# The first tiles of a third stage read and rescaled while the second stage still runs

## What was changed

While the second stage runs, SyncE already issues the loads of the first two h tiles (step 24) and of the first four row tiles of x (step 32), once what is there has been used; the buffers of the third stage are placed anew so that these tiles lie where the second stage is done by then. The zeroing of the block-diagonal keys (kbd) moves on GpSimd behind the thirteenth part of the ternary weights, their four copies and the scaled bias on VectorE into steps 36 to 41. GpSimd makes the six tap matrices (tapd) in slots 1310 to 1580 of the third stage instead of at its start. ScalarE and TensorE no longer wait for b_done at the start of the stage: ScalarE waits for the scale of h ahead of SHIFT, and for b_done only ahead of QT. X1 of the first group moves to slots -4 and -2, ahead of SHIFT. The last step of the second stage multiplies gate and up in two halves, the first released when the first half of its up product is there.

```diff
+            for half in range(2) if n == NH - 1 else (slice(0, 2),):
+                V.wait_ge(up_mm, n + (1 if half != 0 else 0))
+                if half == 0:
+                    V.wait_ge(mean_mm, 2)
+                ins = ve.scalar_tensor_tensor(out=h_r[:, n % HR, :].rearrange("p (a t) -> p a t", a=2)[:, half],
+                                              in0=up_pair(n)[:, half], scalar=us[:, i:i + 1],
...
+            ins.then_inc(h_done, 1)
...
+            if n == BIAS_AT:
+                V.wait_ge(const_c_loaded, NCONST_C)
+                ve.tensor_scalar(bq_s[:, :], bq_sb[:, :], INV_SQRT_HD, None, ALU.mult).then_inc(kd_copied, 1)
+            if KEYS_AT <= n < KEYS_AT + HPC:
+                V.wait_ge(edges_done, 1)
+                h = n - KEYS_AT
+                rows = slice(h * HD, (h + 1) * HD)
+                ins = ve.tensor_copy(kbd[rows, :, :, (h % 2) * TXT:(h % 2 + 1) * TXT],
+                                     kT[rows, :, :].rearrange("p m (b k) -> p b m k", b=NB))
...
+            if part == KEYS_AFTER:
+                G.wait_ge(wd_rounded, KC)
+                gp.memset(kbd[:, :, :, :], 0.0).then_inc(edges_done, 1)
...
+            if n == HIN_AT:
+                S.wait_ge(xq_step, 2 * XQ_STEPS)
+                for r in range(HR):
+                    S.wait_ge(h_stored[r], 16 * ((2 * NI - 1 - r) // HR + 1))
+                for tile in range(2):
+                    load_tile(tile)
+            if n == X2_AT:
+                S.wait_ge(xq_step, 2 * XQ_STEPS * NB)
+                load_x(0)
+                load_x(1)
...
+    FIRST = -4
+    TAPS_AT, TAPS_EVERY = 1310, 54
...
+    MOVED1 = {(X1, 0): (-4, -2)}
...
     def vector_C():
-        ve.tensor_scalar(bq_s[:, :], bq_sb[:, :], INV_SQRT_HD, None, ALU.mult).then_inc(kd_copied, 1)
-        V.wait_ge(edges_done, 1)
-        for h in range(HPC):
...
-        ins.then_inc(kd_copied, 1)
...
     def scalar_C():
-        A.wait_ge(b_done, 1)
-
         def attention(q):
             for g, i, t in at1(q, SHIFT):
+                A.wait_ge(hscale_step, 4)
                 A.wait_ge(hin_loaded[i], 16 * (g + 1))
...
             for g, i, t in at1(q, QT):
+                A.wait_ge(b_done, 1)
...
     def tensor_C():
-        T.wait_ge(b_done, 1)
-
...
     def gpsimd_C():
         G.wait_ge(b_done, 1)
-        gp.memset(kbd[:, :, :, :], 0.0).then_inc(edges_done, 1)
-        gp.memset(h1[:, :, 0:2], 0.0)
-        for j, c in enumerate(PE_TAPS):
-            for k in range(3):
-                ins = gp.tensor_scalar(tapd[:, j, k, :], ident[:, :], cw_sb[:, c, k:k + 1], None, ALU.mult)
...
+        def tap_weights(q):
+            if q == TAPS_AT:
+                gp.memset(h1[:, :, 0:2], 0.0)
+            n, r = divmod(q - TAPS_AT, TAPS_EVERY)
+            if r == 0 and 0 <= n < 3 * len(PE_TAPS):
...
     def sync_C():
         S.wait_ge(b_done, 1)
...
             for g, i, t in at1(q, X2LOAD):
-                load_x(g)
+                if g >= 2:
+                    load_x(g)
...
-        for t in range(2):
-            load_tile(t)
```

More of the change, by code:

```diff
@@ L99, in flamingo @@
     wsum = sb("wsum", [P, 2])
+    bq_s = sb("bq_scaled", [P, KC])
     ln1_scale = sb("ln1_scale", [P, NT])
@@ L926, in flamingo @@
     NH = NB * NI
+    INV_SQRT_HD = 1.0 / float(HD) ** 0.5
     TERN_AT = 2
@@ L934, in flamingo @@
     DOWN_EVERY = 9
+    HIN_AT, X2_AT = 24, 32
+    KEYS_AFTER, BIAS_AT, KEYS_AT = 12, 36, 38
     DOWN_STORED, DOWN_TURNED = 16 * KC, 16 * (KC + NI)
@@ L998, in vector_B @@
             V.wait_ge(silu_done, n + 1)
-            V.wait_ge(up_mm, n + 1)
             V.wait_ge(h_stored[n % HR], 16 * (n // HR))
             V.wait_ge(a_done, 1)
-            ve.scalar_tensor_tensor(out=h_r[:, n % HR, :], in0=up_pair(n), scalar=us[:, i:i + 1],
-                                    in1=silu_r[:, n % 2, :].rearrange("p (a t) -> p a t", a=2), op0=ALU.mult,
-                                    op1=ALU.mult).then_inc(h_done, 1)
+            for half in range(2) if n == NH - 1 else (slice(0, 2),):
[4 more added lines that the diff above has]
+                                              in0=up_pair(n)[:, half], scalar=us[:, i:i + 1],
+                                              in1=silu_r[:, n % 2, :].rearrange("p (a t) -> p a t", a=2)[:, half],
+                                              op0=ALU.mult, op1=ALU.mult)
+            ins.then_inc(h_done, 1)
             V.wait_ge(h_done, 2 * n + 1)
@@ L1021, in vector_B @@
                 ve.tensor_scalar(bo_row[:, :], bo_row[:, :], tg[:, 1:2], None, ALU.mult).then_inc(mask_done, 1)
+            if n == BIAS_AT:
[7 more added lines that the diff above has]
+                                     kT[rows, :, :].rearrange("p m (b k) -> p b m k", b=NB))
+                if h == HPC - 1:
+                    ins.then_inc(kd_copied, 1)
             if n == DOWN_EVERY * (KC - 1) + 4:
@@ L1126, in up @@
             mm = product(up_pair(n), wuT, n, half)
+            if n == NH - 1 and half == 0:
+                mm.then_inc(mean_mm, 1)
             if half == 1:
@@ L1162, in gpsimd_B, with load_tile, load_x @@
             gp.tensor_scalar(row, row, MAGIC + 1.0, MAGIC - 1.0, ALU.min, ALU.max).then_inc(tern_clipped, 1)
+            if part == KEYS_AFTER:
+                G.wait_ge(wd_rounded, KC)
+                gp.memset(kbd[:, :, :, :], 0.0).then_inc(edges_done, 1)
+    def load_tile(t):
+        S.wait_ge(hq_done, t - 1)
+        cols = slice(t % TPB * P, (t % TPB + 1) * P)
+        sp.dma_start(hin[:, t % 2], h_dram[t // TPB][:, :, cols]).then_inc(hin_loaded[t % 2], 16)
+    def load_x(g):
+        S.wait_ge(ln3_done, TPG * (g + 1 - GR))
+        S.wait_ge(x3_stored[g % GR], 16 * TPG * (g // GR))
+        rows = x[g * GRP:(g + 1) * GRP, :].rearrange("(i p) d -> p i d", p=P)
+        sp.dma_start(x2[:, g % GR * TPG:(g % GR + 1) * TPG, :], rows).then_inc(x2_loaded[g % GR], 16)
     def sync_B():
@@ L1237, in flamingo @@
     rstds = sb("rstds", [P, 2, NT], stack=cc, side="right")
-    bq_s = sb("bq_scaled", [P, KC], stack=cc, side="right")
     acc4 = sb("acc_last", [P, HC, NB], stack=cc, side="right")
@@ L1245, in flamingo @@
     pc = ExitStack()
-    hin = sb("hin", [P, 2, NI, P], stack=pc)
-    hq = sb("hq", [P, 2, NI, P], BF16, stack=pc)
     dscb = sb("down_out", [P, 2, D], stack=pc)
@@ L1251, in flamingo @@
     qT = sb("qT", [P, KC, GRP], stack=pc)
+    oT = sb("attn_outT", [P, 2, KC, P], stack=pc)
+    hq = sb("hq", [P, 2, NI, P], BF16, stack=pc)
+    hin = sb("hin", [P, 2, NI, P], stack=pc)
+    st6 = sb("st6", [P, 2, TPG, 6], stack=pc)
+    mx = sb("mx", [P, 2, 3, HEADS], stack=pc)
     X2R = 8
@@ L1254, in flamingo @@
     x2 = sb("x2", [P, X2R, D], stack=pc)
-    kbd = sb("k_diag", [P, NB, KC, 2 * TXT], stack=pc)
     sc = sb("scores", [P, 2, HEADS, TXT], stack=pc)
     pT = sb("probT", [P, 2, PAIRS, P], stack=pc)
-    oT = sb("attn_outT", [P, 2, KC, P], stack=pc)
     x3n = sb("x3n", [P, 2, D], stack=pc)
+    kbd = sb("k_diag", [P, NB, KC, 2 * TXT], stack=pc)
     X3R = 2
     x3q = sb("x3q", [P, X3R, D], BF16, stack=pc)
-    st6 = sb("st6", [P, 2, TPG, 6], stack=pc)
-    mx = sb("mx", [P, 2, 3, HEADS], stack=pc)
     pc.close()
@@ L1302, in flamingo @@
                                                        sem("w2_mm"), sem("out_done"))
-    INV_SQRT_HD = 1.0 / float(HD) ** 0.5
     BY_HEAD = [P, HEADS, TXT]
@@ L1385, in hit, with slots1 @@
                 yield k, i
+    MOVED1 = {(X1, 0): (-4, -2)}
+    def slots1(slots, g):
+        return MOVED1.get((slots, g), slots)
+    placed1 = {}
     def at1(q, slots):
-        for g, i in hit(q, slots, N1, NG):
+        if slots not in placed1:
+            placed1[slots] = {}
+            for g in range(NG):
+                for i, s in enumerate(slots1(slots, g)):
+                    placed1[slots].setdefault(s + g * N1, []).append((g, i))
+        for g, i in placed1[slots].get(q, ()):
             yield g, i, g * TPG + i
@@ L1400, in turns @@
         slots = sorted((s + k * period + off, name, k * len(ss) + i) for name, ss, period, count, off in uses
-                       for i, s in enumerate(ss) for k in range(count))
+                       for k in range(count) for i, s in enumerate(slots1(ss, k) if period == N1 else ss))
         return {(name, n): u + 1 for u, (_, name, n) in enumerate(slots)}
@@ L1465, in vector_C @@
     def vector_C():
-        ve.tensor_scalar(bq_s[:, :], bq_sb[:, :], INV_SQRT_HD, None, ALU.mult).then_inc(kd_copied, 1)
-        V.wait_ge(edges_done, 1)
-        for h in range(HPC):
-            rows = slice(h * HD, (h + 1) * HD)
-            ins = ve.tensor_copy(kbd[rows, :, :, (h % 2) * TXT:(h % 2 + 1) * TXT],
-                                 kT[rows, :, :].rearrange("p m (b k) -> p b m k", b=NB))
-        ins.then_inc(kd_copied, 1)
         steps = [0]
@@ L1670, in last_block @@
             add_rows(f, TPK - 1, LAST_BANK[TPK - 1])
-        for q in range(QEND):
+        for q in range(FIRST, QEND):
             attention(q)
```

(14 more changed lines are left out.)

## The computation

```python
# first layer's feed-forward
xq = act_fake_quant(layernorm(x))
h_raw = silu(xq @ q(w_gate).T) * (xq @ q(w_up).T)          # 4096 x 1408
scale = sigmoid(clip_down) * max(abs(h_raw)) / 127          # over ALL of h_raw
h = clip(round(h_raw / scale), -128, 127) * scale
x = x + tanh(g_ffn[0]) * (h @ q(w_down).T)
# second layer's attention over 64 context rows, 16 heads of 32
q_ = layernorm(x) @ Wq.T + bq
p = softmax(q_ @ k.T / sqrt(32) masked)
x = x + tanh(g_xattn[1]) * ((p @ v) @ Wo.T + bo)
# then the second layer's feed-forward (ternary weights, a depthwise convolution of three taps)
```

## Baseline

| | us |
|---|---|
| median of three runs | 1915.39 |
| profiled execution, its own time | 1913.22 |
| its span | 1911.4 |
| busy: PE / DVE / ACT / POOL | 1578.7 / 1718.4 / 1461.6 / 578.9 |
| mean granted TensorE clock | 0.986 |

### Profiler output for the unedited kernel

The page is one execution under the profiler, slowest core; times in us unless marked ns, Lnnn a source line. Parts: engine busy times, 40 slices in busy tenths (PEclk is TensorE's granted clock), DMA queues, the critical chain, the costliest instruction groups (busy, mean ns, idle before and its releaser), DMA issues.

```text
span 1911.4 us, 24370 instructions
## 1 busy us (share of the span) xinstructions
PE 1578.7 (83%) x9414; PEld 710.9 (37%) x9481; DVE 1718.4 (90%) x2634; ACT 1461.6 (76%) x1076; POOL 578.9 (30%) x469
## 2 busy tenths in 40 slices
PE   7778965698657975787489978999999987999987
PEld 4222211132111321232134435666666652444443
DVE  6999999999999999989789967999999758999997
ACT  4899999999999999999846645545555437887880
POOL 1000000000000000000011126666666644998991
PEclk9999999999999999999989989999999999999998
DMA  5000200020000012100348773333333111122212
GB/s 207 1 22 15 76 12 1 23 76 19 6 1 1 17 39 100 55 12 12 129 160 318 269 198 120 107 107 103 111 116 96 45 56 39 45 78 77 67 56 77
DMA packets 123270, 146.54 MB, mean 77 GB/s; under 512 B 31375, under 2 KB 80655, under 8 KB 122771
## 3 DMA queue, kind: packets, MB, share of 16 engines
q1 hardware_dynamic: 123154, 144.98, 23.0%
HBM read 87.55 MB, written 51.77 MB: 73 GB/s over the span
## 4 chain that ended last, share of the span: by engine, by line
ACT 44%; PE 33%; DVE 13%; POOL 4%; issue 4%; DMA 2%; SPq 0%; DVEq 0%; ACTq 0%; POOLq 0%
ACT unit L595 41%; PE psum L1114 7%; PE psum L1796 5%; PE psum L1830 5%; PE psum L1782 3%; DVE unit L499 2%; POOL h L1971 2%; PE psum L1806 2%; PE psum L1823 2%; PE psum L1853 2%; DVE psum L1562 2%; DVE psum L1567 1%; POOL hidden L1988 1%; PE psum L1815 1%; PE psum L1885 1%
## 5 line engine op out<-in xcount | busy, mean ns | idle before, releaser
L595 ACT ACTIVATE unit<-unit 128x4096 f32<-128x4096 f32 x244 | 857.5, 3613 | 1.0 <-DVE unit L499 0.8
L499 DVE TENSOR_SCALAR unit<-feat_proj,text_proj 128x1024 f32<-128x1024 f32 x976 | 667.8, 747 | 50.5 <-PE psum L747 47.5
L747 PE MATMUL psum<-unit,w_pad 128*32 128x512 f32 x3904 | 470.6, 600 | 222.9 <-ACT unit L595 222.7
L747 PEld LDWEIGHTS psum<-unit,w_pad 128*32 128x32 f32 x3904 | 102.2, 109 | 537.9 <-ACT unit L595 380.9
L1853 PE MATMUL psum<-xq_block,w_q 128*128 128x512 bf16 x489 | 119.7, 385 | 15.8 <-ACT h L1729 11.1
L1971 POOL TENSOR_TENSOR h<-h,arow 128x512 f32<-128x512 f32 x104 | 125.8, 1232 | 19.5 <-ACT h L1729 19.5
L650 PE MATMUL psum<-xnT,W_sb 128*128 128x512 f32 x256 | 123.4, 610 | 1.9 <-ACT xnT L549 1.9
L798 POOL TENSOR_SCALAR rstd<-mv 128x8 f32<-128x8 f32 (+1 forms) x5 | 1.7, 334 | 403.4 <-DVE mv L250 403.4
L1704 ACT ACTIVATE scores<-scores 128x1024 f32<-128x1024 f32 x32 | 33.9, 1059 | 113.9 <-POOL scores L1957 113.9
L1988 POOL TENSOR_TENSOR hidden<-hidden,srow 128x2048 f32<-128x2048 f32 x28 | 114.4, 4084 | 10.0 <-DVE hidden_q L1597 9.7
L1796 PE MATMUL psum<-xnT_c,wq_sb 128*128 128x256 f32 x512 | 115.7, 379 | 1.4 <-ACT xnT_c L1691 1.4
(11 more groups left out here) (263 smaller groups left out, 2688.1 us busy)
## 6 DMA issues: line engine op xcount, KB each, us to landing
h_scratch<-h SPq DMA_DIRECT2D x44, 512.0 KB, 3.3
hin<-h_scratch SPq DMA_DIRECT2D x32, 704.0 KB, 4.7
xin<-in_x SPq DMA_DIRECT2D x8, 1024.0 KB, 6.5
x<-in_x SPq DMA_DIRECT2D x16, 512.0 KB, 3.6
x_scratch<-x SPq DMA_DIRECT2D x32, 256.0 KB, 2.0
x3in<-x_scratch SPq DMA_DIRECT2D x31, 256.0 KB, 4.0
out_rows<-x3in SPq DMA_DIRECT2D x28, 256.0 KB, 2.0
xnT_scratch<-xnT SPq DMA_DIRECT2D x6, 1024.0 KB, 5.7
```

The costliest lines, as they stand in the source:

```text
L499: ins = ve.tensor_scalar(units[:, n % 3, k, :], FP[:, bi % 2, k, :], TP[:, k, n:n + 1], None, ALU.add)
L595: ac.activation(units[:, n % 3], units[:, n % 3], ACT.Tanh).then_inc(unit_tanh, 1)
L747: mm = te.matmul(psum[k * TG:(k + 1) * TG, 3 + 2 * grp + half, :], w_pad[:, k, TG - 1 - tt:2 * TG - 1 - tt], units[:, n % 3, k, half * BAN ...
```

## On the chip

New time over old: 0.9957, so close to no change.

| | before | after |
|---|---|---|
| median of the runs | 1916.45 us (4 runs, 1914.12 to 1918.14) | 1906.83 us (4 runs, 1905.13 to 1908.35) |
| profiled execution: its time, span | 1913.22, 1911.4 us | 1905.13, 1903.3 us |

The ratio is 0.9957, with a 95% interval of 0.9942 to 0.9971: the kernel became faster by about 8 us (8.2 us by the ratio, 5.6 to 11.1 by its interval; the two medians lie 9.6 us apart).

A forecast was written before the change was run, and what follows sets the result against it. The prediction took the third stage's steady part as bound by TensorE and the stage border by latency. Its sum, -6.9 - 2 + about 0.5 = -8.5 us, gave 1906.9 us; it predicted 1906.5 us, range 1903.0 to 1911.5.

The forecast's parts named there:

- 6.9 us earlier: Stage border: with both loads off the path, TensorE starts about 6.9 us earlier, 6.3 us from ScalarE starting at the scale.
- halving the last product of the second stage: End of second stage: halving uses VectorE's 0.92 us wait and hides half of the product's 1.28 us, another 0.6 us.
- the keys and the bias: Stage border, VectorE: the moved keys left only time in which it waited anyway.
- another 1 to 3 us: From TensorE's start to GpSimd's addition, 7.05 us: row already made and shorter TensorE idle time save 1 to 3 us.
- the pipeline fill 8 to 10 us sooner: Third stage: no input left that doesn't come earlier, so its pipeline fills 8 to 10 us sooner, carried to the end.
- The allowance of 0.5 us for tap matrices: GpSimd's steady part: tap matrices cost 1 us at most, through VectorE slowed beside it; about 0.5 us added in the sum.
- The four key copies: Second stage, VectorE: copies of 0.73 us each in steps where it idles 0.92 us, which should be free.
- The slower side: Second-stage loads delay stores and transposed weight reads; tap matrices make TensorE wait in six groups; 6 us each, ending at 1919.5 us.

## Looking back

### Why the prediction was right

The prediction was 1906.5 us, the measured time 1906.83 us. The cause it named is the measured one, but one of its terms was too large, and the whole time hid that.

**Main cause, as forecast.** At the border of the two stages TensorE waited for a chain of single steps. Before, the first h tile was loaded only after the second stage's last semaphore (b_done), 4.9 us, and ScalarE scaled it from 1134.11 on. With the load done early ScalarE starts when the scale is known, at 1128.15 us. The forecast said that TensorE's down projection would start 6.9 us earlier, 0.6 of it from halving the last product of the second stage; counted from the first SiLU of the second stage, ahead of which nothing was changed, it starts 6.78 us earlier (159.50 us after it instead of 166.28). The halved product is about 0.5 of this: counted from the same SiLU it ended at 153.58 us instead of 154.03. With the h loads alone put back, the down projection moved back by 6.17 us (4.8 us of load, the rest mainly the wait for b_done ahead of it), the first query projection by 5.3 of the 7.0 us gained, and the time was 1913.2 us, 0.9996 of the kernel before.

**A second condition that the prediction passed over.** It said that the keys and the bias, moved on VectorE from the border into the second stage, had filled only time in which VectorE waited anyway. That was true before and is not true without the load: VectorE was done with the keys at 1133.91 us, just before the load landed at 1134.0. With the keys and the bias alone put back the first query projection came 4.1 us later and the time was 1911.45 us. The two losses, 5.3 and 4.1 us, add up to more than the 7.0 us gained, as they must where either of two parallel chains can hold the same step. The prediction's sum was not hurt by this, since the change moved both.

**The term that was mis-sized.** For the stretch from the down projection to GpSimd's addition of the first row (the first tile of 128 rows of x) and beyond, the prediction took another 1 to 3 us, put in as 2, and had the pipeline fill 8 to 10 us sooner. The addition did come 1.27 us sooner behind the projection's start (5.78 instead of 7.05 us). But from there to the normalised row it took 4.43 us instead of 3.49, and the first query projection, with which TensorE's dense work starts, gained 7.03 us in all, only 0.25 more than the 6.78 of the start: 0.25 us is what the term of 2 us measured. Two things kept it small. First, the prediction had counted on the shorter idle time of TensorE, but its clock was at 0.50 again in the first matmuls, although it had been idle for 3.89 us instead of 10.22; with 23 matmuls without use around that time it stayed at 1.00 and the row was added 2.33 us earlier. The Trainium skill, in "TensorE: Matmul & The Clock Gate", section "What's actually happening", says that the count of slow matmuls at a kernel's start differs from run to run of the same kernel; in the middle of this one the traces agree: the first 11 held the row back for 4.9 us in the changed kernel and for 3.9 us in a run that had altered nothing ahead of them. Second, VectorE had the clip of the third h tile ahead of the first row's moments (the mean and variance for the layer norm), and that tile's load starts only when the first tile's buffer is free (issued at 1131.25 us, behind the first tile's clip, which ended at 1131.18). With both removed, the first query projection came 2.53 us earlier than in the changed kernel; with the clock alone 1.0 us. So the 2 us existed, and the change didn't reach them.

**The added costs.** The allowance of 0.5 us for tap matrices in the steady part was not needed: from the first query projection to one late output projection of the attention (its start at 1549.60 us before, 1543.31 after) it took 390.77 us before and 390.78 us after. So what was gained at the query projection was still there at that late point of the attention. The four key copies took 0.67 to 0.69 us each, in idle time of VectorE: the 43rd of the second stage's 44 steps started its product 149.30 us after the first SiLU before, 149.39 us after. The slower side that the prediction named (delayed stores and transposed reads in the second stage, waits of TensorE for the tap matrices) did not come about, as the same two pairs of numbers show. Its time of 1919.5 us isn't its own sum either: two times 6 us on 1906.9 us are 1918.9 us.

**Why the whole time fitted all the same.** Between the SiLU and the query projection the change brought 7.0 us, where the sum had 8.9 (6.9 and 2). The measured ratio, 0.9957 with an interval from 0.9942 to 0.9971, says 8.2 us, but also allows 5.6. In the two profiled executions, 1.8 us of the 8.1 arose behind the altered stretch, 1.3 of them because TensorE's clock was low in two groups of its operations near the end before (1.05 us for four, 2.09 us for eight) and not after (0.67 and 1.17 us). That was chance and not the change: from the late output projection to the end the seven traces of the changed kernel and its variants took 360.0 to 362.6 us, and the 361.8 us of the kernel before lie among them. That forecast and measured time lie within 0.4 us is luck too: the terms add up to 8.4 us, or 1907.0 us, from which the prediction went to 1906.5 without a reason, and the median of the kernel before moved by 1.1 us with one more run.

**What stays open.** No run put the tap matrices back to the start of the third stage, or the last product of the second stage back into one piece. The six tap matrices took GpSimd 6.27 us there before. Started at the changed kernel's border, at about 1129.4 us, they would by this be done near 1135.8 us, ahead of the first addition at 1137.01 (an estimate); whether the clips on VectorE would have slowed beside them isn't shown.

### What to carry to other kernels

When a wait is taken off the border between two stages, look for what ran beside it: work that was free in its shadow becomes the next wait, and here it would have given back 4.1 of 7.0 us. The gain then goes only as far as the next thing that the shorter chain needs; follow the second and third tile as well as the first. A change in one stretch is best sized between two marks of the trace on either side of it, since the time behind the marks scattered here by 3.4 us, more than the terms in question.

### What was not expected of the hardware

- One operation on 128x4 elements, the scaled bias, took 1.85 us on VectorE where it started beside GpSimd's memset of 1.80 us (before, and with the keys put back), and 0.16 us where it stood alone in the second stage. The Trainium skill, "SBUF — State Buffer", section "SBUF: two separate sides", has VectorE in certain modes and GpSimd take turns at a shared port pair, whoever comes second being blocked for the whole operation. The lengths agree, and so do the clips of 128x1408 that took 0.9 us alone and 1.4 to 1.6 us beside GpSimd's addition. Which of the two came first these rows don't settle: the profile has the slowed VectorE operation start 0.03 us ahead of the memset.
- TensorE, idle for 3.89 us after the dense work of the second stage, was at a clock of 0.50 in its next matmuls, as after 10.22 us. The eight traces took up to 3.4 us more or less for the work from the first query projection to the end, which no experiment altered by intent (750.8 to 754.1 us).
